# Self-attention q and k computed with features in the partitions, and brought to the score stacks through DRAM instead of TensorE transposes

### Which function is being tuned?

```python
q_amp = _split_heads(softplus(x @ Wq_amp.T));  k_amp = _split_heads(softplus(x @ Wk_amp.T))
q_phi = _split_heads(pi * tanh(x @ Wq_phi.T)); k_phi = _split_heads(pi * tanh(x @ Wk_phi.T))
q_amp = q_amp / sqrt(mean(q_amp * q_amp, axis=-1, keepdims=True) + eps)      # per token and head; k_amp the same
q_cos, q_sin = q_amp * cos(q_phi), q_amp * sin(q_phi)                        # k the same
scores = (q_cos . k_cos + q_sin . k_sin) / sqrt(16) * exp(score_log_scale)   # causal softmax, then attn @ v
...
x = layernorm(x + self_attention(x)); x = layernorm(x + cross_attention(x, ctx)); x = layernorm(x + ffn(x))
```

### What does the change do?

The amplitude and phase projections of a batch become four products with 128 features in the partitions and 512 tokens in the columns (block m: q or k by m % 2, heads 0 to 7 or 8 to 15 by m // 2). The sum of squares per head, before a VectorE reduction, becomes a product on TensorE with a matrix of ones in 16x16 blocks; the reciprocal root is taken on ScalarE from PSUM for all 512 columns, with the head's scale in the exponent's bias, and multiplied in on GpSimd block by block. The f16 high and low parts are made contiguously, 8 pairs of VectorE instructions for a batch, sent to a DRAM scratch (8 transfers of 256 KB) and read back to the stacks (32 transfers of 128 KB). The token-major split, the 128 transposes of a batch and the 16 copies to the stacks go. The plan of the slots is changed, with an own plan for turn 0; waits on the stacks become waits on transfers.

```diff
 class Plan:
-    K2_LATE: dict = field(default_factory=lambda: {6: 0, 16: 1})
+    K2_LATE: dict = field(default_factory=lambda: {12: 0, 16: 1})
-    SPLIT1_LATE: dict = field(default_factory=lambda: each(7, 2))
-    T1_LATE: dict = field(default_factory=lambda: each(11, 2))
+    SPLIT1_LATE: dict = field(default_factory=lambda: each(3, 2))
+    STACK1_LATE: int = 11
     AMP: dict = field(default_factory=lambda: each(26, 3))
     SUMS: dict = field(default_factory=lambda: each(28, 3))
     PHI: dict = field(default_factory=lambda: {27: 0, 30: 1, 33: 2, 36: 3})
-    RS_AT: int = 40
     TRIG_AT: int = 40
-    SPLIT1_EARLY: dict = field(default_factory=lambda: each(47, 3))
-    T1_EARLY: dict = field(default_factory=lambda: each(49, 3))
+    SPLIT1_EARLY: dict = field(default_factory=lambda: {46: 0, 47: 1, 49: 2, 52: 3})
...
+SECOND = Plan(SELF_START=(5, 10, 20, 25), SPLIT1_LATE=each(7, 2), STACK1_LATE=15, K2_LATE={16: 0, 18: 1}, ATT1_AT=35,
+              WO1_AT=(37, 38), STATS1_AT=38, NORM1_AT=40, X1_AT=41, X1T_AT=43)
+PLANS = {FIRST_TURN: ALONE, FIRST_TURN + 1: FILL, 0: SECOND}
...
 # SyncE
+            def send1(b, half, i):
+                send(b, self_use(half, i), "split1", 4 * half + i)
+            def stack1(b, half, i):
+                if half:
+                    wait(sp_, b, "scores1", G1 // 2 - 1)
+                else:
+                    wait(sp_, b.back(1), "scores1", G1 - 1)
+                use = self_use(half, i)
+                stack(b, use, q1_st if use[0] == "q1" else k1_st, lambda term: term * F + use[2] * DH)
+            def stack(b, use, dst, first_row):
...
+                for part, terms in enumerate(((0, 1), (2, 3)) if use[0][0] == "q" else ((0, 2), (1, 3))):
+                    for term in terms:
+                        row = first_row(term)
+                        sp_.dma_start(dst[row:row + DH], scratch[job % 8, part].rearrange("(h d) s -> d h s", h=HALF)
+                                      ).then_inc(st_in[r], 16)
...
 # GpSimd
+            def scale_features(b, m):
+                wait(pool, b, "rs", m)
+                nc.gpsimd.tensor_tensor(sp[:, m, :], sp[:, m, :], tt[:, m, :], ALU.mult).then_inc(sem["amp_n"], 1)
...
 # ScalarE
-                    wait(act, b, "ss1", 2 * i + 1)
+                    wait(act, b, "ss1" if b.exact else "amp_n", 2 * i + 1)
                     nc.scalar.activation(tt[:, h, :], sn[:, h, :], ACT.Sin, scale=PI_IN).then_inc(sem["sin"], 1)
...
+            def feature_rs(b, m):
+                act.wait_ge(*filled(b, ("ss", m)))
+                nc.scalar.activation(tt[:, m, :], bank(b, ("ss", m))[:, :], ACT.Ln, bias=SELF_EPS, scale=1.0 / DH
+                                     ).then_inc(sem["rs_ln"], 1)
+                wait(act, b, "rs_ln", m)
+                bias = q_bias[:, m // 2:m // 2 + 1] if m % 2 == 0 else 0.0
+                nc.scalar.activation(tt[:, m, :], tt[:, m, :], ACT.Exp, bias=bias, scale=-0.5).then_inc(sem["rs"], 1)
-            def stack_k1(b, half, a):
-                act.wait_ge(*filled(b, ("kT1", half, a)))
-                nc.scalar.activation(k1_st[:, :, a * P:(a + 1) * P], bank16(b, ("kT1", half, a)).rearrange(
-                    "p (h c) -> p h c", h=HALF), ACT.Copy).then_inc(sem["k1_stacked"], 1)
...
 # VectorE
-            def split_self(b, half, a):
...
-            def stack_self(b, half, a):
...
+            def split1(b, half, i):
+                use, n = self_use(half, i), 4 * half + i
+                m = n // 2
+                s = buffer(b, use).rearrange("p h t f -> p (h t f)")
+                hi, lo = s[:, 0:S], s[:, S:2 * S]
+                src, ready = (sn, "w_cos") if use[2] == 0 else (tt, "w_sin")
+                take_buffer(b, use)
+                wait(dve, b, ready, m)
+                v.tensor_copy(hi, src[:, m, :]).then_inc(sem["hi1"], 1)
+                wait(dve, b, "hi1", n)
+                v.tensor_tensor(lo, src[:, m, :], hi, ALU.subtract).then_inc(sem["split1"], 1)
...
-                    if P_ is not None and n in at.SUMS:
-                        sum_squares(P_, at.SUMS[n])
-                    if P_ is not None and n == at.RS_AT:
-                        scale_rs(P_)
...
 # TensorE
-            def self_job(b, half, a):
-                wait(pe, b, "dup1", 3 * (half * TB + a))
-                staged(b, ("qT1", half, a))
-                wait(pe, b, "dup1", 3 * (half * TB + a) + 2)
-                staged(b, ("kT1", half, a))
+            def features(b, name, m, w):
+                claim(b, (name, m))
+                c0 = m % 2 * D + m // 2 * P
+                for c in range(DC):
+                    i = mm(bank(b, (name, m))[:, :], w[:, c, c0:c0 + P], xT[:, c, :], start=(c == 0), stop=(c == DC - 1))
+                i.then_inc(sem["misc_full"], 1)
+            def feature_sums(b, m):
+                claim(b, ("ss", m))
+                wait(pe, b, "sq1", m)
+                mm(bank(b, ("ss", m))[:, :], blocks[:], tt[:, m, :], start=True, stop=True).then_inc(sem["misc_full"], 1)
...
                 if g == 0 and q % 2 == 0:
                     half = q // 2
-                    wait(pe, b, "q1_stacked", half * TB + TB - 1)
-                    wait(pe, b, "k1_stacked", half * TB + TB - 1)
+                    for i in range(4):
+                        r, count = BANKS.sent[b.n, self_use(half, i)]
+                        pe.wait_ge(st_in[r], 16 * TERMS * count)
```

More of the change, by code:

```diff
@@ L179, in slot_uses, with self_use @@
     return uses
+def self_use(half, i):
+    return ("q1", "k1")[i // 2], half, i % 2
 def slot_jobs(at, n):
@@ L189, in slot_jobs @@
     if n in at.SPLIT1_LATE:
-        jobs += [("A", (name, 1, at.SPLIT1_LATE[n])) for name in ("qT1", "kT1")]
+        jobs += [("A", self_use(1, at.SPLIT1_LATE[n]))]
     if n in at.K2_EARLY:
@@ L195, in slot_jobs @@
     if n in at.SPLIT1_EARLY:
-        jobs += [("P", (name, 0, at.SPLIT1_EARLY[n])) for name in ("qT1", "kT1")]
+        jobs += [("P", self_use(0, at.SPLIT1_EARLY[n]))]
     return jobs
@@ L374, in build @@
         lam_prod = ex[:, 1, 0:2 * D].rearrange("p (n d) -> p n d", d=D)
+        ss, rs = (ex[:, 5, i * TB * 2 * H:(i + 1) * TB * 2 * H].rearrange("p (a g) -> p a g", a=TB) for i in range(2))
         oT = sb("oT", [2, S])
@@ L551, in load_mask, with send @@
                               ).then_inc(sem[f"mask_in{n % 2}"], 16)
-            def send2(b, name, half, j):
-                use = (name, half, j)
+            def send(b, use, split, k_split):
+                job = BANKS.job[b.n, use][0]
                 r, k = BANKS.sent[b.n, use]
-                wait(sp_, b, name + "_split", 2 * half + j)
+                wait(sp_, b, split, k_split)
+                if k > 2:
+                    sp_.wait_ge(st_in[r], 16 * TERMS * (k - 2))
+                sp_.dma_start(scratch[job % 8].rearrange("t p s -> p t s"),
+                              buffer(b, use).rearrange("p h t f -> p (h t f)").rearrange("p (t s) -> p t s", t=2)
+                              ).then_inc(stag_out[r], 16)
@@ L564, in stack2, with send2 @@
+            def send2(b, name, half, j):
+                send(b, (name, half, j), name + "_split", 2 * half + j)
             def stack2(b, name, half, j):
[L566 to L569, removed]
                 wait(sp_, b.back(1), "scores2", G2 // 2 * (half + 1) - 1)
[L571 to L575, removed]
+                st = q_st if name == "q2" else k_st
+                stack(b, (name, half, j), st[:, half * HALF:(half + 1) * HALF, :], lambda term: j * (P // 2) + term * DH)
@@ L604, in _ @@
                         stack2(A, "q2", 0, at.Q2_EARLY[n - 2])
+                    if P_ is not None and n - 2 in at.SPLIT1_EARLY:
+                        stack1(P_, 0, at.SPLIT1_EARLY[n - 2])
+                    if A is not None and n == at.STACK1_LATE:
+                        for i in range(4):
+                            stack1(A, 1, i)
+                    if A is not None and n in at.SPLIT1_LATE:
+                        send1(A, 1, at.SPLIT1_LATE[n])
                     if X is not None and n in at.K2_LATE:
@@ L612, in _ @@
                         send2(A, "q2", 0, at.Q2_EARLY[n])
+                    if P_ is not None and n in at.SPLIT1_EARLY:
+                        send1(P_, 0, at.SPLIT1_EARLY[n])
                     if n in at.SCANS:
@@ L658, in _ @@
             nc.gpsimd.tensor_copy(ident16[:], ident[:]).then_inc(pool_const, 1)
+            in_blocks = blocks[:].rearrange("p (h d) -> p h d", d=DH)
+            nc.gpsimd.affine_select(out=in_blocks, in_=tt[:, 0, 0:P].rearrange("p (h d) -> p h d", d=DH), compare_op=ALU.is_ge,
+                                    fill=0.0, base=0, pattern=[[-DH, P // DH], [0, DH]], channel_multiplier=1
+                                    ).then_inc(pool_const, 1)
+            pool.wait_ge(pool_const, 8)
+            nc.gpsimd.affine_select(out=in_blocks, in_=in_blocks, compare_op=ALU.is_ge, fill=0.0, base=DH - 1,
```

(42 more changed lines are left out.)

88 lines of the change are left out of this document (30 added, 58 removed).

### What does the profiler show before the change?

The page is one execution under the profiler, slowest core; times in us unless marked ns, Lnnn a source line. Parts: engine busy times, 40 slices in busy tenths (PEclk is TensorE's granted clock), DMA queues, the critical chain, the costliest instruction groups (busy, mean ns, idle before and its releaser), DMA issues.

```text
span 1428.2 us, 21413 instructions
## 1 busy us (share of the span) xinstructions
PE 1179.3 (83%) x7586; PEld 499.0 (35%) x7586; DVE 926.4 (65%) x2359; ACT 901.7 (63%) x1023; POOL 439.6 (31%) x506
## 2 busy tenths in 40 slices
PE   5686889888997888979898889978889788889864
PEld 2343333324343343424333243333434233323213
DVE  4637454866568665767668665677656776646655
ACT  5452675685666856666666756568576675656661
POOL 6144113422253222622245132442225322300120
PEclk9797899999999999999998999999999999999896
DMA  5005574665737655485636748366654756688710
GB/s 173 1 1 108 131 193 137 145 179 123 179 124 161 163 157 135 118 206 127 170 106 152 185 111 200 111 160 174 136 158 129 164 144 166 183 198 247 264 56 16
DMA packets 104894, 206.85 MB, mean 145 GB/s; under 512 B 10384, under 2 KB 66320, under 8 KB 104784
## 3 DMA queue, kind: packets, MB, share of 16 engines
q1 hardware_dynamic: 103696, 201.51, 54.5%
q0 software_dynamic: 1088, 3.93, 0.7%
HBM read 184.43 MB, written 20.97 MB: 144 GB/s over the span
## 4 chain that ended last, share of the span: by engine, by line
PE 53%; DVE 23%; ACT 9%; issue 8%; DMA 4%; POOL 2%; SPq 1%; DVEq 0%; ACTq 0%; POOLq 0%
PE psM L1565 18%; PE psO L1723 11%; PE psM L1576 8%; PE psS L1702 5%; PE psM L1636 5%; ACT ex L833 4%; PE psO L1684 4%; PE psS L1669 3%; DVE mask_t L1007 3%; ACT ex L825 2%; DVE stag L1107 2%; DVE stag L1111 2%; DMA scratch<-stag 2%; POOL y L720 2%; ACT L789 1%
## 5 line engine op out<-in xcount | busy, mean ns | idle before, releaser
L833 ACT ACTIVATE ex<-psS 128x1024 f32<-128x1024 f32 x512 | 508.0, 1025 | 257.7 <-PE psS L1702 256.2
L1723 PE MATMUL psO<-ex,vals 128*17 128x512 f32 x2048 | 279.9, 619 | 17.2 <-issue 8.3
L694 POOL TENSOR_SCALAR_AFFINE_SELECT ex<-ex 128x256 f32<-128x256 f32 (+1 forms) x224 | 111.2, 511 | 503.5 <-ACT ex L825 502.9
L1702 PE MATMUL psS<-q_st,k_st 64*128 64x512 f16 x1024 | 196.1, 394 | 38.3 <-ACT ex L833 36.1
L1007 DVE SCALAR_TENSOR_TENSOR mask_t<-mask_t 128x512 f32<-128x512 f32 x236 | 176.8, 752 | 49.6 <-DMA mask_t<-mask_dram 49.1
L825 ACT ACTIVATE ex<-psS 128x1024 f32<-128x1024 f32 x160 | 162.6, 1022 | 5.2 <-PE psS L1669 5.1
L1576 PE MATMUL psM<-ident,stag 128*128 128x128 f16 x1024 | 83.4, 237 | 89.8 <-DVE stag L1115 56.1
L1702 PEld LDWEIGHTS psS<-q_st,k_st 64*128 64x128 f16 x1024 | 46.3, 93 | 297.4 <-ACT ex L833 152.9
L906 ACT ACTIVATE k_st<-psM 128x1024 f16<-128x1024 f16 x64 | 66.0, 1031 | 110.6 <-PE psM L1576 109.9
L1130 DVE CAST stag<-psM 128x512 f16<-128x512 f32 x64 | 44.1, 689 | 116.0 <-PE psM L1636 116.0
L1669 PE MATMUL psS<-q_st,k_st 128*128 128x384 f16 (+3 forms) x512 | 98.1, 306 | 23.4 <-ACT ex L825 15.5
(11 more groups left out here) (145 smaller groups left out, 1804.6 us busy)
## 6 DMA issues: line engine op xcount, KB each, us to landing
mask_t<-mask_dram SPq DMA_DIRECT2D x236, 512.0 KB, 4.8
scratch<-stag SPq DMA_DIRECT2D x64, 256.0 KB, 2.5
k_st<-scratch SPq DMA_DIRECT2D x128, 128.0 KB, 6.2
q_st<-scratch SPq DMA_DIRECT2D x128, 128.0 KB, 4.1
q_st<-mask_dram SPq DMA_DIRECT2D x10, 512.0 KB, 6.8
k_st<-mask_dram SPq DMA_DIRECT2D x10, 512.0 KB, 5.7
xT<-xT_dram SPq DMA_DIRECT2D x8, 512.0 KB, 10.6
x_tok<-x_dram SPq DMA_DIRECT2D x8, 512.0 KB, 6.0
```

The costliest lines, as they stand in the source:

```text
L694: nc.gpsimd.affine_select(out=view, in_=view, compare_op=ALU.is_ge, fill=0.0, base=0, pattern=[[0, view.shape[1]], [1, P]], channel_multip ...
L833: nc.scalar.activation(ex2(g), pair(b, 2, g)[:, :], ACT.Exp, scale=DH ** -0.5).then_inc(sem["exps2"], 1)
L1702: i = mm(pair(b, 2, n)[:, j * BANK:(j + 1) * BANK], k_st[rows, h, kb * P:(kb + 1) * P], q_st[rows, h, :], start=True, stop=True)
L1723: ins = mm(psO[cross_side(b, q)][32 * stream:32 * stream + VW, :], vals2[:, kb, 2 * q + hh, :], ex2(2 * i + hh)[:, j * BANK:(j + 1) * BANK ...
```

### How fast was the old version?

| | before |
|---|---|
| median of 3 runs | 1436.65 us |
| the profiled execution: its own time / its span | 1429.88 us / 1428.2 us |
| TensorE (PE) busy, share of the span | 1179.3 us, 83% |
| its weight loads (PEld), overlapping | 499.0 us, 35% |
| VectorE (DVE) | 926.4 us, 65% |
| ScalarE (ACT) | 901.7 us, 63% |
| GpSimd (POOL) | 439.6 us, 31% |
| mean granted TensorE clock | 0.948 of full speed |
| DMA, bytes and mean rate | 206.85 MB, 145 GB/s |
| chain that ended last | PE 53%, DVE 23%, ACT 9%, issue 8%, DMA 4% |

### What did the forecast say?

TensorE, in order, was taken to pace the turn: 9.4 + 10.2 - 2 - 4 = 13.6 us a turn, 109 over eight batches, less 10 (fill) and 15 (other waits), about 84: 1353 us, range 1305 to 1410.

### Faster or slower?

Change in run time: +13.1%.

The changed kernel takes 1622.12 us, the median of 4 runs (1619.38 to 1632.16), against 1435.57 us, the median of 4 runs of the kernel before; the ratio over all of these runs is 1.1313, 95% interval 1.1269 to 1.1358. It is 187 us slower where 84 us less were forecast.

A forecast was written before the change was run, and what follows sets the result against it.

The forecast's parts named there:

- TensorE paces the turn, and work taken from it shortens it: Steady turn: removing the transposes of staged q and k saves 9.4 us busy and 10.2 us idle a turn.
- The block products and GpSimd's late squares cost 6 us a turn: TensorE's program: four added block products cost 2 us a turn, waits for GpSimd's squares 4 us a turn.
- The transfers land inside the slots allowed in the steady plan, and cost 10 us once in the fill: Read-backs land 6.2 us after issue, inside the allowed slots; exposed only during the fill, about 10 us once.
- The DMA share: Per turn: 6 MB added to about 25 would raise it from 0.61 to some 0.75.
- The strongest way to the other side: Rival: crowded transfers and GpSimd's late squares stall TensorE 16 us a turn, ending near 1450 us; slower given 0.10.
- VectorE's 15 to 20 us less a turn is off the path: VectorE loses half-width splits, copies and reductions, 15 to 20 us a turn; off the path, but frees banks earlier.

The follow-up runs named there:

- the last kernel: Changed kernel with short sends and read-backs, early read-backs on GpSimd's queue, and two VectorE orders put back as before the change: 1485.28 us.

### Why was the prediction wrong?

The main cause: the change put 6 MB a turn of small transfers, in a chain of send, landing and read-back on SyncE's one queue, into slots from which it took TensorE's work, and the pipeline then waited for transfers. (A turn is 64 slots, one for each group of cross-attention scores; the read-backs fill the stacks, the operands of the score products.) With sends and read-backs cut to an eighth (seven of eight heads then keep older values) and the early read-backs issued from GpSimd's queue, the kernel took 1472.96 us instead of 1622.12: 149 of the 187 us are these transfers. Neither part alone gives that: with the read-backs merely on GpSimd's queue it took 1626.78 us, with both transfers merely short 1519.48 us. Each seems to hide the other, as bytes and order both have to be through before the same waits; but read-backs from GpSimd's queue also took longer to land (10.5 us at the median for k, 6.6 from SyncE's), so the share of the order alone is not measured.

Point by point:

- *TensorE paces the turn, and work taken from it shortens it.* Right for the slots concerned: slots 11, 13, 15, 17, 48 to 55 and 58, where the transposes stood, lost 19.2 us a turn, against 19.6 forecast. The turn itself was 168.1 us long; 158 was only the length of the window that was read. No term stood for the clock: TensorE was busy 1184.0 us against 1179.3, though the transposes' 83.4 us had gone and the new products of the sums bring some 34 us (an estimate from their 12.8 us in 24 of 64 records); its mean granted clock fell from 0.948 to 0.883.
- *The block products and GpSimd's late squares cost 6 us a turn.* Too low for the products: they took 12.8 us in three turns, 4 us a turn instead of 2, because each of the four stands in the trace as two records of the kind that the price was read from. Too high for the waits, 2.9 us in three turns instead of 4 a turn. It was harmless: slots 24 to 39, where they stand, grew by 1.5 us.
- *The transfers land inside the slots allowed in the steady plan, and cost 10 us once in the fill.* This is the step that failed. The DMA share was forecast well (0.75, and it was 0.75 in a turn), but a mean over a turn says nothing of the stretch where the transfers fall: between 694 and 734 us it was 0.88 to 1.14 in stretches of 8 to 16 us. A read-back was priced at the 6.2 us that it took in the kernel before, and the landing of the send ahead of it was not priced; three of these, one behind the other in SyncE's order, took 5.15, 6.83 and 8.11 us. The median send of 2.5 us in the kernel before hides that a landing of that length is not new: there too one send in this stretch was read back only 8 us after its issue. New is that six rounds stand in a row where there were two.

```profile
442.38 0.38 SPq L560 DMA_DIRECT2D scratch<-stag  x1
...
450.36 1.74 SPq L574 DMA_DIRECT2D q_st<-scratch  x4
```

  And the time allowed for them was itself what the change took away: slots 45 to 58 took 29.1 us before, 21.2 us without their transposes, while the chain of sends and read-backs in them runs from 694.4 to 728.5 us, 34 us. Slot 59 grew by 20.8 us, slots 18 and 19 by 10.7.
- *The strongest way to the other side, crowded transfers and late squares costing 16 us a turn, near 1450 us.* The right cause by half and the wrong size: the stalls came to 42 us a turn, and the squares had next to no part in them. The wait that ended last was VectorE's, for masks that stood behind the read-backs in SyncE's order, 286.1 us in the run after against 49.1 before:

```profile
L1052 DVE SCALAR_TENSOR_TENSOR mask_t<-mask_t 128x512 f32<-128x512 f32 x236 | 177.2, 753 | 286.1 <-DMA mask_t<-mask_dram 286.1
L1007 DVE SCALAR_TENSOR_TENSOR mask_t<-mask_t 128x512 f32<-128x512 f32 x236 | 176.8, 752 | 49.6 <-DMA mask_t<-mask_dram 49.1
```

  It carries the loss more than it makes it: with masks left unwaited the kernel still took 1570.54 us, and TensorE waited for the stacks instead.
- *VectorE's 15 to 20 us less a turn is off the path.* VectorE did get lighter (926.4 to 821.2 us, 13 a batch), yet in two places TensorE met it in its order: at slot 9 behind the late splits, now put earlier, and at slots 43 and 45 behind the cosines, now ahead of the copies that TensorE waits for. These are 10.5 of the 42 us a turn. With the old order back, in the kernel with short transfers, 8 us went from these slots and more came up at slots 51, 18 and 19 (1485.28 against 1472.96 us); in one turn VectorE's instructions ahead of slot 51 ran 4.8 us longer beside GpSimd's. So putting the order back alone did not return them.

The rest of the 187 us: turn 0, with a plan of its own, went from 153.4 to 192.8 us, and the fill grew by 7.9 us (10 were forecast).

The transfers are not all that was wrong. In the kernel with short transfers and the early read-backs on GpSimd's queue a steady turn is 170.1 us, still 2.0 us longer than before the change where 13.6 us less were forecast: slots 9, 18, 19, 43, 45 and 59 together still take 18.9 us more than before, about as much as the transposes gave. The 43 us that its profiled execution is still longer than the one before are some 16 in the fill (where the first batch's transfers keep their size), 8.5 in turn 0, 10 in turns 1 to 5 and 8 after them. What would take them away, masks loaded further ahead or VectorE's stretch from slot 42 to 50 thinned, wasn't tried.

Two places of the Trainium skill bear on this. In "DMA: Bandwidth & Descriptors", section "Issuing engines are not separate DMA queues", the Trainium skill says that transfers issued from several engines run on the same 16 DMA engines, and that issuing from several saves only the issuing time. The runs agree: with full read-backs GpSimd's queue gained nothing (1626.78 us), and with short transfers the same move shortened a turn from 177.8 to 170.1 us, 7.7 us, where the 16 issues taken from SyncE, 0.43 us each, are 6.9 us (an estimate from these rows). In "SBUF — State Buffer", section "Door 1: The DMA port swizzle (why `[64,N]` ≈ `[32,N]`)", the Trainium skill says that a transfer to partitions 0 to 15 reaches 4 of 16 ports and was measured there, at 1 MiB, at 104 GB/s. Each read-back here writes 16 partitions, but 128 KB, and eight of them to several groups of partitions ran together at 129 GB/s, so it is not the same measurement. No run here put them on more partitions, so that reason is not shown.

### What carries over to other kernels?

Work moved from an engine to transfers shortens the very slots in which the transfers should land. So price the transfers against the stretch as it will be, with the DMA share and the landing times of that stretch under its load, and count what stands behind them in the issuing queue, even work as unrelated as a mask test. And when a stall vanishes from one slot after an edit, look at the next waits before believing it: issuing the read-backs later took 15 us from slot 59, put 15 us on slot 1, and left the turn at 194 us.

### What did the runs show of the hardware?

- Read-backs of 1 KB pieces into 16 partitions moved 129 GB/s at a DMA share of 1.14 (726 to 734 us of the kernel after), mask loads in larger pieces 264 GB/s at 0.96 directly after.
- The same four read-backs at the start of the stretch (turn 2, 14.1 to 15.8 us after slot 45's start) took 5.6 to 8.6 us to land when SyncE issued them and 8.2 to 10.4 us when GpSimd did.
- VectorE's instructions that read only SBUF were slower while GpSimd was working through its products of the same stretch: the cast of a 128x512 tile took 1.48 us instead of 0.42, the mask test 1.66 instead of 0.69. GpSimd's timeline of the last kernel for the same time:

```profile
814.59 1.28 POOL L725 TENSOR_TENSOR work<-work 128x512 f32<-128x512 f32 x1
815.83 1.71 POOL L729 TENSOR_TENSOR work<-work 128x512 f32<-128x512 f32 x1
817.50 1.44 POOL L725 TENSOR_TENSOR work<-work 128x512 f32<-128x512 f32 x1
818.91 1.70 POOL L729 TENSOR_TENSOR work<-work 128x512 f32<-128x512 f32 x1
```

  After 820.6 us, when its products had ended, the same cast took 0.42 us (822.15 us). VectorE's cast from PSUM (0.68 us at 813.43) was not slowed.
- A stall costs TensorE twice. It was idle from 709.4 to 729.2 us; the granted clock was 0.50 from 714 to 730 us, the lower of its two levels (1.2 of 2.4 GHz), and 1.00 again from 734 us. The group of value products right behind the stall took 1.91 us, the next one 1.05. And in the same turn the query product of slot 45, behind a wait of 3.2 us, took 2.83 us where it took 1.98 before the change, at a clock of 0.78 (690 to 694 us).
